# Twelve of sixteen layer-2 products made by GpSimd in a two-layer graph attention kernel

**Profile.** One profiled execution on the slowest core, in us unless ns is written; L12 is line 12 of the kernel. 1 busy time (PEld: TensorE's weight loads), 2 busy tenths in 40 slices (PEclk: granted clock), 3 DMA queues, 4 the chain that ended last, 5 costly groups with the idle time before them and its releaser, 6 DMA issues.

```text
span 557.2 us, 16161 instructions
## 1 busy us (share of the span) xinstructions
PE 521.4 (94%) x6482; PEld 478.4 (86%) x6482; DVE 493.7 (89%) x896; ACT 434.4 (78%) x629; POOL 22.7 (4%) x28
## 2 busy tenths in 40 slices
PE   5788999999999999999985998999999999999994
PEld 4466888888888888888874898999999999999994
DVE  3698999999999898989489999999999979799883
ACT  0759998595949494948179979999898979799850
POOL 1300001010100001010110000000000000000000
PEclk9879999999999999999996999999999999999998
DMA  8998679999999999997415453643545355736010
GB/s 270 296 342 282 194 267 404 351 369 333 400 349 395 336 396 338 397 323 296 170 42 184 167 195 104 188 156 124 183 150 188 127 202 151 228 116 190 3 40 21
DMA packets 73423, 129.09 MB, mean 232 GB/s; under 512 B 6616, under 2 KB 14488, under 8 KB 73368
## 3 DMA queue, kind: packets, MB, share of 16 engines
q1 hardware_dynamic: 68632, 125.95, 64.9%
q10 hardware_dynamic: 4736, 2.36, 1.6%
HBM read 109.38 MB, written 18.91 MB: 230 GB/s over the span
## 4 chain that ended last, share of the span: by engine, by line
issue 49%; PE 40%; DVE 7%; DMA 1%; POOL 1%; ACT 1%; SPq 0%; POOLq 0%; DVEq 0%
PE banks L435 39%; DMA b<-in_b 1%; DVE mask L412 1%; DVE mask L416 1%; DVE raw L816 1%; DVE xy L824 1%; PE banks L429 1%; POOL rstd L664 1%; DVE bst L635 1%; DVE sign L401 0%; ACT tb L513 0%; DVE acc L540 0%; DVE bag L642 0%; DVE acc L524 0%; DVE vals L653 0%
## 5 line engine op out<-in xcount | busy, mean ns | idle before, releaser
L435 PE MATMUL banks<-xy,mask 128*128 128x130 f16 x4096 | 245.5, 220 | 3.1 <-DVE mask L416 2.9
L435 PEld LDWEIGHTS banks<-xy,mask 128*128 128x128 fp8e4 x4096 | 242.7, 98 | 3.7 <-issue 2.0
L464 PE MATMUL banks<-xy,mask 128*128 128x258 f16 x2048 | 230.0, 273 | 5.3 <-issue 2.9
L464 PEld LDWEIGHTS banks<-xy,mask 128*128 128x128 fp8e4 x2048 | 198.6, 97 | 35.9 <-issue 6.4
L304 ACT ACTIVATE sign<-edge,nfc 128x1024 int8<-128x1024 f32 x200 | 211.2, 1139 | 0.8 <-DMA edge<-f_rows 0.8
L271 ACT ACTIVATE sign<-f1bc,nfc 128x512 int8 (+1 forms) x256 | 160.6, 719 | 0.0
L354 DVE TENSOR_SCALAR edge<-raw 128x2048 uint8<-128x2048 int32 x64 | 77.9, 1219 | 0.2 <-issue 0.2
L495 ACT ACTIVATE tb<-banks,uvcur 128x258 f32<-128x258 f32 x32 | 15.1, 473 | 58.3 <-PE banks L464 58.3
L364 DVE SCALAR_TENSOR_TENSOR mask<-edge,sign 128x512 int32<-128x512 int32 x64 | 43.5, 680 | 2.9 <-ACT sign L271 1.9
L372 DVE SCALAR_TENSOR_TENSOR mask<-edge,mask 128x512 int32<-128x512 int32 x64 | 43.7, 683 | 0.1
L401 DVE TENSOR_SCALAR sign<-edge,nfc 128x1024 int8<-128x1024 f32 x56 | 41.4, 740 | 0.0
(11 more groups left out here) (146 smaller groups left out, 283.5 us busy)
## 6 DMA issues: line engine op xcount, KB each, us to landing
raw<-in_adjT SPq DMA_DIRECT2D x64, 1024.0 KB, 7.3
codes<-edge SPq DMA_DIRECT2D x64, 256.0 KB, 7.2
f1bc<-codes SPq DMA_DIRECT2D x32, 512.0 KB, 3.6
featT<-codes SPq DMA_DIRECT2D x32, 512.0 KB, 3.6
edge<-f_rows SPq DMA_DIRECT2D x8, 512.0 KB, 4.6
x<-in_x ACTq DMA_DIRECT2D x4, 512.0 KB, 11.4
featT<-in_inlayer2T SPq DMA_DIRECT2D x4, 512.0 KB, 8.4
result<-x SPq DMA_DIRECT2D x3, 512.0 KB, 5.1
```

Source lines behind the costliest of these rows:

```text
L435: mm = nc.tensor.matmul(bank[k][:, 130 * kind:130 * kind + 130], mask1(g, kind)[:, c], v[:, G * g + j, hh, kind, :, :], start=False, stop= ...
L464: mm = nc.tensor.matmul(sums(L, k, 0)[kind], mask_of(L, g, kind, 0)[:, c], v[:, t, 0, kind, :, :], start=begin, stop=end)
```

**Old kernel.**

- measured time, median of 3 (lowest, highest): 558.03 us (556.88, 558.84)
- the profiled execution: its own time, its span: 559.37 us, 557.2 us
- mean granted clock of TensorE: 0.977
- TensorE busy: 521.4 us (94%)
- VectorE busy: 493.7 us (89%)
- ScalarE busy: 434.4 us (78%)
- GpSimd busy: 22.7 us (4%), 28 instructions
- layer 2's mask products on TensorE, L435: 4096 instructions, 245.5 us

**Computes.**

```python
def _L1_gnn_ref(h, adj, W1, b1, W2, b2, W3, b3, a):       # layer 2 of the kernel ("L1")
    W1h, W2h, W3h = ((h @ W.T + b).reshape(n, HEADS, C) for W, b in ((W1, b1), (W2, b2), (W3, b3)))
    s1 = jnp.einsum('nhc,hc->nh', W1h, a[:, :C])
    s2 = jnp.einsum('nhc,hc->nh', W2h, a[:, C:])
    e = jax.nn.leaky_relu(s1[:, None, :] + s2[None, :, :], 0.2)
    e = jnp.where(adj[:, :, None] == 1, e, NEG)
    att = jax.nn.softmax(e, axis=1)
    return jnp.einsum('ijh,jhc->ihc', att, W3h).reshape(n, HEADS * C)

h = jnp.maximum(_layernorm(x), 0.0)
x = x + _L0_gnn_ref(h, L0_gnn_inlayer2, adj, ...)         # layer 1: one head, slope 0.01
h = jnp.maximum(_layernorm(x), 0.0)
x = x + _L1_gnn_ref(h, adj, ...)
```

**Patch.** Products 3 to 14 of layer 2 go to GpSimd, which begins on them as soon as the values and the exponentials are there and makes all twelve in a row. Each product of layer 2 gets a room of 520 f32 columns of its own in `raw` (number 0 and number 15 share one), so that no product waits for a room but number 15. VectorE keeps products 0, 1, 2 and 15. ScalarE waits for `pool_prod` at the twelve. Layer 1 stays as it was.

```diff
--- before.py
+++ after.py
@@ -52,6 +52,7 @@
 COPIES = (0, 1, 2, 3, 4, 6, 7)
 TILES_A = 6 * KT
 VMAX = 31.0
+POOLED = range(3, 15)
 WARM = 8
 
 
@@ -197,6 +198,7 @@
         v_ready = sem("v_ready")
         v_copied = sem("v_copied")
         v_ones = sem("v_ones")
+        pool_prod = sem("pool_prod")
         fc_done = sem("fc_done")
         dve_step = sem("dve_step")
         out_done = sem("out_done")
@@ -788,7 +790,10 @@
 
         def product(L, q):
 
-            room = prod[q % 3] if L is L0 else raw[:, q % 3, :].bitcast(F32)
+            if L is L0:
+                room = prod[q % 3]
+            else:
+                room = raw[:, :, :].rearrange("p g i -> p (g i)").bitcast(F32)[:, 520 * ((q + 14) % 15):520 * ((q + 14) % 15) + 520]
             return room[:, 0:2 * G * L["Wd"]].rearrange("p (m w) -> p m w", w=L["Wd"])
 
         def part(L, q, r):
@@ -808,15 +813,22 @@
                     dve.wait_ge(v_copied, COPIES.index(g) + 1)
                 else:
                     dve.wait_ge(v_ready, 1)
-            if q >= 3:
+            if q >= 3 and L is L0:
 
                 dve.wait_ge(L["xy_ready"], q - 2)
+            if q == 15:
+
+                dve.wait_ge(L["xy_ready"], 1)
+            multiply(nc.vector, L, q).then_inc(L["prod_done"], 1)
+
+        def multiply(eng, L, q):
+
+            g, hh, Wd = q % NG, q // NG, L["Wd"]
             v = vals[:, G * g:G * g + G, hh * Wd:hh * Wd + Wd]
             e = E[:, :, G * g:G * g + G, hh].rearrange("p k t -> p t k")
-            nc.vector.tensor_tensor(product(L, q).rearrange("p (m k) w -> p m k w", k=2),
-                                    v.unsqueeze(2).broadcast_to([P, G, 2, Wd]),
-                                    e.unsqueeze(3).broadcast_to([P, G, 2, Wd]),
-                                    ALU.mult).then_inc(L["prod_done"], 1)
+            return eng.tensor_tensor(product(L, q).rearrange("p (m k) w -> p m k w", k=2),
+                                     v.unsqueeze(2).broadcast_to([P, G, 2, Wd]),
+                                     e.unsqueeze(3).broadcast_to([P, G, 2, Wd]), ALU.mult)
 
         def vector_low(dve, L, g):
 
@@ -827,14 +839,19 @@
 
         def vector_split(dve, L, g):
 
-            if g < NG:
+            if g < NG and g not in POOLED:
                 vector_product(dve, L, g)
             if g >= LAG:
                 vector_low(dve, L, g - LAG)
 
         def scalar_split(act, L, g):
 
-            act.wait_ge(L["prod_done"], g + 1)
+            if L is L1 and g in POOLED:
+                act.wait_ge(pool_prod, g - POOLED.start + 1)
+            elif L is L1 and g >= POOLED.stop:
+                act.wait_ge(L["prod_done"], g + 1 - len(POOLED))
+            else:
+                act.wait_ge(L["prod_done"], g + 1)
             nc.scalar.activation(part(L, g, 0), product(L, g), ACT.Copy, scale=1.0 / LO).then_inc(L["hi_done"], 1)
 
         vsum_bank = bank[6][:, SPARE:SPARE + D + 1]
@@ -1135,6 +1152,12 @@
             for c in range(NB):
                 pool.wait_ge(trans_mm, c + 1)
                 nc.gpsimd.memset(vals3(L1)[:, KT * c:KT * c + KT, :, D // 2:D // 2 + 1], WSC * LO).then_inc(v_ones, 1)
+            pool.wait_ge(v_copied, len(COPIES))
+            pool.wait_ge(v_ready, 1)
+            pool.wait_ge(v_ones, NB)
+            pool.wait_ge(L1["exp_done"], 1)
+            for q in POOLED:
+                multiply(nc.gpsimd, L1, q).then_inc(pool_prod, 1)
 
         @block.scalar
         def _(act):
@@ -1436,8 +1459,8 @@
                         if at[m] == g:
                             step(dve, p - 1, *earlier)
                     n = NG * p + g
-                    if n in OTHER_HEAD:
-                        vector_product(dve, L1, NG + OTHER_HEAD.index(n))
+                    if n == OTHER_HEAD[-1]:
+                        vector_product(dve, L1, 2 * NG - 1)
                     if n - LOW_LAG in OTHER_HEAD:
                         vector_low(dve, L1, NG + OTHER_HEAD.index(n - LOW_LAG))
 
```

**Effect.** The kernel now needs 1.4% more time.

The changed kernel takes 565.48 us (median of 4, 564.57 to 566.08) against 557.89 us before (median of 4, 556.88 to 558.84): ratio 1.014, 95% interval 1.0121 to 1.0159. It is 7.6 us slower. The profiled execution has a span of 564.2 us.

The account below looks back on a forecast made before the run. TensorE's layer-2 matrix work bounds the kernel from 312 us. Half to two thirds of 8 to 22 us of holding, minus 3 us of products and 2 us of waits, gave +3 to +12, likeliest +8: 566 us, range 555.5 to 577.

Parts of the forecast that it names:

- Where the work bounds the kernel: From 312 us on, layer 2's matrix work on TensorE sets the time; only its waits for masks can be bought.
- GpSimd is in time: In layer 2, ScalarE takes product 3 some 10 us after GpSimd may begin, then one per 4 us.
- The two engines take turns: Between 296 and about 325 us, each GpSimd product blocks VectorE for its whole length, 0.69 to 1.8 us.
- How much of the hold is on the path: Of the holding in layer 2's first pass, perhaps half to two thirds lies on the path.
- five products (3 us) gone: Five products leave VectorE in layer 2's first pass, so its masks come about 3 us earlier.
- 2 us of TensorE's waits absorbed: TensorE's mask waits in layer 2 vanish: at most 1.7 us in the first pass, 0.6 in the second.
- The +8 us: Likeliest net change of the kernel's time, within +3 to +12 us, from holding minus products gone and waits absorbed.
- A hold of 8 to 22 us: Total holding of VectorE by the twelve GpSimd products in layer 2, at 0.69 to 1.8 us each.
- The clean offload of 2 us: Rival: in layer 2 the engines overlap freely, only mask waits vanish, time 556 us; faster by over 0.3% had chance 0.2.

**Why the prediction was right, and which of its terms were off.**

The forecast was 566 us, range 555.5 to 577, slower with a chance of 0.6. Measured were 565.48 us, against 557.89 before.

**The main cause.** Each GpSimd product held one VectorE instruction for about 0.87 us, twelve times within 19 us (a mask instruction took 2.09 us for 1.22, a 128x520 one 1.56 for 0.69). That is 10.2 us, all of it ahead of the mask of layer 2's second group, for which TensorE then waited. It was shown by a run in which GpSimd made twelve products that nobody read, with VectorE's work unchanged: 567.58 us against 557.61, with mask instructions of 2.10 us and signs of 1.56 in its timeline. With memsets of about the same total length instead the masks kept 1.22 us and the kernel took 559.23 us (the median of eleven executions, of which two took 571).

**Where the work bounds the kernel: right.** I said that TensorE sets the time once it is full and that only its waits for masks can be won or lost. Both kernels have 515 products of TensorE between 370 and 400 us. With the unread products moved to the seventh pass, where TensorE is full, VectorE was held for 6.1 us and the kernel lost 3.2 us (560.81 against 557.61): VectorE's lead took up about half.

**GpSimd is in time: right.** No engine waited for it in the changed kernel.

**The two engines take turns: right in kind.** I expected a product to stand in VectorE's way for its whole length, 0.69 to 1.8 us; it was 0.87, of a product that takes 1.07 alone. The Trainium skill ("SBUF — State Buffer", Who interferes with whom) says that a VectorE instruction with two SBUF inputs contends with a GpSimd instruction that reads SBUF and not with one that only writes it; the runs agree, 2.10 us beside reading products and 1.22 beside memsets. The Trainium skill (same section) also counts `tensor_scalar` among those that can take the port pair shared with GpSimd in a faster mode, and the one-input signs agree: 0.75 us before, 1.56 beside products, 1.23 to 1.64 beside memsets in one execution and 14.07 in another. The Trainium skill ("GPSIMD Engine Reference", 3.1) gives about 2.6 cycles per element for a two-input instruction, from which 520 elements would be an estimated 1.13 us; the trace has 1.07.

**How much of the hold is on the path: off.** I put half to two thirds of it on the path, less five products (3 us) gone from VectorE by then and 2 us of TensorE's waits absorbed. In fact all twelve holds fell ahead of the second group, since GpSimd was done at 313 us and not at 325. By then only one product was gone (0.61 us): VectorE still made the first three itself. The 2 us of absorbed waits were right: waits of 1.20 and 0.26 us in the first pass vanished and that of the second shrank by 0.61.

**The +8 us were partly luck.** A hold of 8 to 22 us, half to two thirds of it, less 5 us, is -1 to +9 us, and not the +3 to +12 that I wrote. With the measured hold of 10.2 us these terms give 0 to +2. The forecast was met since a share that was too small and deductions that were too large were made up for by a hold taken too large.

**A term that was missing: TensorE's clock.** TensorE waited 3.65 us for the second group. It began the group at a granted clock of 1.00 (314.2 to 315.2 us), which then fell to 0.50 (316.2 to 318.2). From 314.2 to 318.2 us 46 products were done, where 4 us hold 68 at the later rate of 515 in 30 us: 22 products of 58 ns, 1.3 us. Before, the longest wait there was 1.20 us and the clock stayed at 1.00 from 305.5 to 330 us. In the run with unread products, with a wait of 4.40 us, it was 0.50 from 313.7 to 318.

**The sum.** From the start of TensorE's first wait in layer 2 to its third pass the profiled executions took 72.0 us before and 80.5 after, 8.5 us more. TensorE's waits for masks grew by 5.2 us at the first mask and by 1.6 us in all behind it, together 6.8; the other 1.7 us are slower products. Of these 0.7 lie in the first group, where TensorE began at a clock of 0.50 for about 4 us and before for 2.8; 1.0 lie behind it, the 1.3 us above less some short gaps that TensorE had before. In the terms of the forecast: 10.2 us of hold, less 0.6 for the product gone, less 2.1 of waits absorbed, plus 1.0 for the clock, are 8.5. The first group's 0.7 is no term here, as TensorE then waits for a mask all the same. The spans differ by 7.0 us only, since the profiled execution of before came to this stretch 1.4 us later (294.29 for 292.84), at work that the change does not touch. The medians differ by 7.6 us, and the executions of before by up to 2.0 (556.88 to 558.84).

**The clean offload of 2 us: not there to be had this way.** It assumed that a product taken off VectorE frees 0.61 us. With each product started at about its old moment the kernel took 558.03 us against 557.69. Eleven of the twelve products held one of VectorE's instructions, mostly by 0.8 us, more than the 0.61 that a product saves, and TensorE's waits for masks did not shrink (7.3 and 2.8 us, for 6.3 and 2.9 before).

**What to carry to other kernels.**

Before moving a two-input elementwise instruction from VectorE to GpSimd, compare what VectorE spends on it with what it will be held for while GpSimd reads: here 0.61 us against 0.87, a loss for VectorE wherever the two engines meet, and a loss of time where another engine waits for VectorE. Keep such GpSimd work out of the stretch in which another engine waits for VectorE's first results. A GpSimd queue that runs ahead as soon as its inputs are there puts all its holds into that stretch; a wait per instruction spreads them, which here took the time from 565.48 us back to 558.03.

**What the runs showed of the hardware that was not expected.**

- The turns are one for one while both engines have work. Twelve products took 18.65 us in the changed kernel, and beside them twelve VectorE instructions were longer, by 0.78 to 0.87 us, whether they had been 0.16, 0.69 or 1.22 us long. One alone, of 0.28 us right behind a held one, kept its length.
- A one-input instruction was held by memsets. In one execution of the kernel with memsets, of 571.03 us, a sign instruction of 0.75 us was not done until the memsets were. So in this execution the series of memsets kept its turn to the end. Why it did so here and not in the execution of 560.1 us stays open.

```profile
294.07 18.08 POOL L1149 MEMSET raw<- 128x1040 f32 x20 [7.98 <-ACT E L779]
...
297.48 1.22 DVE L417 SCALAR_TENSOR_TENSOR mask<-f1bc,mask 128x1024 int32<-128x1024 int32 x1
...
298.62 14.07 DVE L402 TENSOR_SCALAR sign<-edge,nfc 128x1024 int8<-128x1024 f32 x1
```
